# Edge groups as two halves of 256, with f32r one-hot products and a third bank in attention

## What was changed

Groups still hold 512 edges, but each half of 256 lies in one tile of targets, so padding is less and 83 groups remain. Each half has its own accumulator and its own addition. The feature sums use two f32r parts in place of three bf16 parts, and ScalarE builds 5 of every 16 one-hots. All records are blanked by one early transfer, and the ranking comes before the features. The target expansion uses two f32r parts in place of three bf16 parts, with the one-hot copied twice (f32r and bf16). In attention the transposes go to three banks in six turns, the last inside the mixing.

```diff
-GROUPS = (EDGES + TILES * (GROUP - 1)) // GROUP
-GROUPS += -GROUPS % SLOTS
-FULL = -(-EDGES // GROUP)
+PART = GROUP // 2
+GROUPS = -(-((EDGES + TILES * (PART - 1)) // PART) // 2)
...
+def in_tiles(rows):
+
+    return rows.rearrange("(h p t) c -> p h t c", p=P, t=SUB // 2)
...
-        parts = [sb(f"attr_parts{b}", [EP, 3, CHUNK, EA96], BF16) for b in range(2)]
+        parts = [sb(f"attr_parts{b}", [EP, 2, CHUNK, EA96], F32R) for b in range(2)]
-        hot = [sb(f"other_hot{f}", [EP, COLS], BF16) for f in range(CHUNK)]
+        hot = [sb(f"other_hot{f}", [EP, COLS], F32R) for f in range(HOTS)]
+        apart = sb("apart", [EP, COLS], F16)
...
-                    for b in range(TILES):
-                        group = sp.value_load(last_group[0:1, b:b + 1], min_val=0, max_val=GROUPS - 1)
-
-                        sp.wait_ge(blanked, 16 * (b + 1))
-                        sp.dma_start(k.records[bass.ds(group * GROUP, GROUP), :].rearrange("(p t) c -> p (t c)", p=P),
-                                     empty).then_inc(blanked, 16)
...
+                act.wait_ge(blank_ready, 1)
+                act.dma_start(k.records.rearrange("(g p t) c -> p g (t c)", p=P, t=SUB),
+                              blank[:].rearrange("p t c -> p (t c)")[:, None, :].broadcast_to([P, GROUPS, SUB * REC])
+                              ).then_inc(blanked, 16)
...
+                    for i, f in enumerate(ACT_HOTS):
...
+                        nc.scalar.activation(apart[:], k.node[0:EP, :], ACT.Abs, bias=other_c[n.two][:, f:f + 1],
+                                             scale=-1.0).then_inc(apart_ready, 1)
...
+                        nc.scalar.activation(hot[f % HOTS][:], apart[:], ACT.Relu, bias=k.ones[0:EP, 0:1], scale=-1.0
+                                             ).then_inc(act_hot_ready, 1)
...
-                use_features(Turn(0, 0, SLOTS, chunks))
...
-                use_features(Turn(0, 1, SLOTS, chunks))
...
                 def fill(n):
                     add_keys(n)
-                    if n.reaches(2):
-                        use_features(n)
-
-                over_chunks(dve, fill)
+                    use_features(n)
+
+                over_chunks(dve, fill, place_groups)
...
                             for c, (c0, cw) in enumerate(CHUNKS):
-                                last = nc.tensor.matmul(ps[n.two][:, c, 0:cw], key_hot[n.two][:, t], other_hot[t][:, c0:c0 + cw],
-                                                        start=t == 0, stop=t == SUB - 1)
+                                last = nc.tensor.matmul(ps[half][:, c, 0:cw], key_hot[n.two][:, t], other_hot[t][:, c0:c0 + cw],
+                                                        start=t % 2 == 0, stop=t % 2 == 1)
...
-                            if t == SUB - 2 and near(-1).exists():
-                                add(near(-1))
+                            if t > 0 and near(-1).exists():
+                                add(near(-1), t - 1)
...
-                    for j in range(3):
+                    for j in range(2):
                         last = nc.tensor.matmul(ps_target[t % 2], hot_t[n.two][:, t * P:(t + 1) * P],
-                                                k.p1_parts[:, bass.ds(row_tile * (3 * 384) + j * 384, 384)],
-                                                start=j == 0, stop=j == 2)
+                                                k.p1_parts[:, bass.ds(row_tile * (2 * 384) + j * 384, 384)],
+                                                start=j == 0, stop=j == 1)
...
-                    s.activation(hot_t[n.two][:], ps_hot, ACT.Copy).then_inc(hot_copied, 1)
+                    s.activation(hot_t[n.two][:], ps_hot, ACT.Copy)
+                    s.activation(hot_tb[n.two][:], ps_hot, ACT.Copy).then_inc(hot_copied, 1)
...
-        ps_sum = [k.psum[:, 4 + b] for b in range(2)]
+        ps_sum = [k.psum[:, 4 + b] for b in range(4)]
...
-                        if t == 2 and near(-1).exists():
-                            add(near(-1))
+                        if t % 2 == 0 and near(-1).exists():
+                            add(near(-1), t // 2)
...
+        turns = ((0, 4, 0, -1), (4, 4, 1, -2), (8, 3, 2, None), (11, 4, 0, 0), (15, 4, 1, 1), (19, 1, 0, 3))
+        loads_a_pair = len(turns)
...
-        ps_t = [k.psum[:, 5 + b] for b in range(2)]
+        ps_t = [k.psum[:, 5], k.psum[:, 6], k.psum[:, 7]]
...
-                        turn(*pair(0))
-                        mix(*pair(0))
+                        for l in range(loads_a_pair - 1):
+                            turn(*pair(0), l)
+                        for c in range(TILES):
+                            if c == TILES - 3:
+                                turn(*pair(0), loads_a_pair - 1)
+                            mix(*pair(0), c)
```

More of the change, by code:

```diff
@@ L39 @@
 CHUNK = 16
+HOTS = 8
+ACT_HOTS = tuple(range(2, CHUNK, 3))
+DVE_HOTS = tuple(f for f in range(CHUNK) if f not in ACT_HOTS)
 EA96, EA32, EA4 = 96, 32, 4
@@ L125, in at, with groups_in @@
         step(lambda d: Turn(rnd, slot + d, slots, count))
+    whole = count // slots - 1
     for g in range(-ahead, peeled * slots):
         at(0, g)
-    with engine.Fori(peeled, count // slots - 1) as i:
+    with engine.Fori(peeled, whole) as i:
         for slot in range(slots):
             at(i, slot)
-    for g in range(count - slots, count + behind):
+    for g in range(whole * slots, count + behind):
         at(0, g)
+def groups_in(slot):
+    return len(range(slot, GROUPS, SLOTS))
+def in_tiles(rows):
+    return rows.rearrange("(h p t) c -> p h t c", p=P, t=SUB // 2)
 def over_groups(engine, step, ahead, behind):
@@ L232, in fetch @@
                     sp.dma_start(stage[b][:, :, C_SH:C_OTHER], ea4[:, at]).then_inc(ends_in[b], 16)
[L234 to L240, removed]
-                    for b in range(TILES):
-                        group = sp.value_load(last_group[0:1, b:b + 1], min_val=0, max_val=GROUPS - 1)
-                        sp.wait_ge(blanked, 16 * (b + 1))
-                        sp.dma_start(k.records[bass.ds(group * GROUP, GROUP), :].rearrange("(p t) c -> p (t c)", p=P),
-                                     empty).then_inc(blanked, 16)
[L248 to L253, removed]
+                over_chunks(sp, fetch)
             @block.gpsimd
@@ L296, in add_up @@
                 def add_up(n):
-                    pe.wait_ge(split_dve, 2 * n.g + 2)
+                    pe.wait_ge(split_dve, n.g + 1)
                     for f in range(CHUNK):
-                        pe.wait_ge(hot_ready, n.g * CHUNK + f + 1)
-                        for j in range(3):
+                        if f in ACT_HOTS:
+                            pe.wait_ge(act_hot_ready, n.g * len(ACT_HOTS) + ACT_HOTS.index(f) + 1)
+                        else:
+                            pe.wait_ge(hot_ready, n.g * len(DVE_HOTS) + DVE_HOTS.index(f) + 1)
+                        for j in range(2):
                             for c0, cw in CHUNKS:
-                                mm = nc.tensor.matmul(ps_sums[:, c0:c0 + cw], parts[n.two][:, j, f], hot[f][:, c0:c0 + cw],
+                                mm = nc.tensor.matmul(ps_sums[:, c0:c0 + cw], parts[n.two][:, j, f], hot[f % HOTS][:, c0:c0 + cw],
                                                       start=n.fixed and n.g == 0 and f == 0 and j == 0,
-                                                      stop=n.fixed and n.g == chunks - 1 and f == CHUNK - 1 and j == 2)
+                                                      stop=n.fixed and n.g == chunks - 1 and f == CHUNK - 1 and j == 1)
                         mm.then_inc(hot_used, 1)
-                over_chunks(pe, add_up, sum_totals)
+                sum_totals()
+                over_chunks(pe, add_up)
             @block.scalar
@@ L353, in use_features @@
                     dve.wait_ge(features_in[n.slot], 16 * n.round + 16)
[L354 to L360, removed]
+                    dve.wait_ge(split_act, n.g + 1)
+                    v.tensor_tensor(part[:, 1], wide[n.slot][:], part[:, 0].bitcast(F32), ALU.subtract
+                                    ).then_inc(split_dve, 1)
                     dve.wait_ge(picked, n.g + 1)
[L362 to L366, removed]
+                    for f in DVE_HOTS:
+                        if n.reaches(1) or f >= HOTS:
+                            dve.wait_ge(hot_used, n.g * CHUNK + f - HOTS + 1)
+                        v.tensor_scalar(hot[f % HOTS][:], k.node[0:EP, :], other[:, f:f + 1], None,
                                         ALU.is_equal).then_inc(hot_ready, 1)
@@ L536, in _ @@
                                 sp.sem_inc(k.sp_ready, 1)
-                            sp.dma_start(record[n.slot][:], k.records[bass.ds(n.g * GROUP, GROUP), :]
-                                         .rearrange("(p t) c -> p t c", p=P)).then_inc(rec_in[n.slot], 16)
+                            sp.dma_start(record[n.slot][:].rearrange("p (h t) c -> p h t c", h=2),
```

(123 more changed lines are left out.)

79 lines of the change are left out of this document (44 added, 35 removed).

## What the kernel has to compute

```python
edge_index = jnp.stack([src, dst])
x = _layernorm(x + _L0_gnn_ref(x, edge_attr_96, edge_index, 1250, ...))       # segment sum of 96 edge features, then an MLP
x = _layernorm(x + _L1_gnn_ref(x, edge_attr_4, edge_attr_32, edge_index, ...))  # messages along edges
x = _layernorm(x + _L2_gnn_ref(x, edge_index, ...))                           # mean of neighbours
x = _layernorm(x + _L3_gnn_ref(x, edge_index, ...))                           # 2 layers, 8 heads
...
# in _L0: agg = segment_sum(edge_feat, dst, n_nodes)
# in _L1, per edge, with edge_dst, edge_src = edge_index:
ip1 = jnp.einsum('eum,eum->eu', p1[edge_dst], p1[edge_src]) / 3.0
w = ssp(edge_attr @ W_f1) @ W_f2 * (ssp(s0 @ W_s1) @ W_s2)
out = jax.ops.segment_sum(edge_feat, edge_dst, num_segments=N)
# in _L3: softmax over the edges of a target, per head
```

## Baseline

| what | value |
|---|---|
| time, median of 3 (lowest to highest) | 4280.23 us (4279.01 to 4285.22) |
| profiled execution: time, span | 4282.65 us, 4280.9 us |
| TensorE busy in the span | 3726.6 us, 87% |
| VectorE busy | 2383.0 us, 56% |
| ScalarE busy | 1804.6 us, 42% |
| GpSimd busy | 1909.4 us, 45% |
| moved to and from memory | 365.63 MB, mean 85 GB/s |

### Its profile

The page is one execution under the profiler, slowest core; times in us unless marked ns, Lnnn a source line. Parts: engine busy times, 40 slices in busy tenths (PEclk is TensorE's granted clock), DMA queues, the critical chain, the costliest instruction groups (busy, mean ns, idle before and its releaser), DMA issues. The chain is left out here.

```text
span 4280.9 us, 64999 instructions
## 1 busy us (share of the span) xinstructions
PE 3726.6 (87%) x19522; PEld 2469.6 (58%) x19523; DVE 2383.0 (56%) x4238; ACT 1804.6 (42%) x3558; POOL 1909.4 (45%) x1967
## 2 busy tenths in 40 slices
PE   7999929999817999979999999976979998899984
PEld 4666614444514777747777777753545775457762
DVE  6344415555453999968888888854222344224345
ACT  1110105555412555546666666631014663036631
POOL 1888875444312666649999999920000000000001
PEclk9999969999956999989999999988999999999997
DMA  3222222121312666685555555522101000000000
GB/s 91 53 48 49 51 43 59 35 59 33 119 32 73 205 197 198 195 173 160 160 158 158 160 160 157 158 96 97 38 1 49 25 19 1 20 19 20 25 1 24
DMA packets 332609, 365.63 MB, mean 85 GB/s; under 512 B 127765, under 2 KB 272273, under 8 KB 332218
## 3 DMA queue, kind: packets, MB, share of 16 engines
q0 software_dynamic: 60928, 168.30, 15.0%
q1 hardware_dynamic: 253606, 176.95, 14.6%
q10 hardware_dynamic: 17940, 18.58, 1.3%
HBM read 312.07 MB, written 51.28 MB: 85 GB/s over the span
## 5 line engine op out<-in xcount | busy, mean ns | idle before, releaser
L302 PE MATMUL psum<-other_hot,attr_parts 125*96 125x512 bf16 (+1 forms) x2880 | 523.9, 345 | 44.1 <-DVE other_hot L366 44.1
L1626 PEld LDWEIGHTS psum<-message,scaled 128*128 128x128 f32 x2112 | 401.5, 190 | 206.2 <-issue 169.8
L282 POOL DMA_INDIRECT records<-stage,index x320 | 440.0, 1375 | 180.1 <-issue 180.1
L1626 PE MATMUL psum<-message,scaled 128*128 128x256 f32 x2112 | 514.3, 380 | 0.0
L302 PEld LDWEIGHTS psum<-other_hot,attr_parts 125*96 125x96 bf16 x2880 | 341.1, 123 | 225.9 <-DVE attr_parts L360 31.8
L1589 POOL TENSOR_SCALAR mhot<-lane,rec_m 128x128 bf16<-128x128 f16 x352 | 465.3, 1322 | 12.3
L1658 ACT ACTIVATE scaled<-mhot,rec_m 128x128 f32<-128x128 bf16 x1408 | 445.3, 390 | 2.2 <-POOL mhot L1589 2.2
L1579 POOL DMA_INDIRECT xsrc<-xs_d,rec_m x352 | 365.8, 1039 | 101.6 <-issue 64.9
L1290 POOL DMA_INDIRECT source<-p_d,rec_h x352 | 334.0, 949 | 170.0 <-issue 79.3
L1624 PE MATMUL psum<-message,scaled 128*128 128x512 f32 x704 | 359.8, 592 | 0.0
L1647 ACT ACTIVATE left<-psum 128x512 f32<-128x512 f32 x352 | 210.1, 597 | 322.6 <-PE psum L1611 322.6
(11 more groups left out here) (289 smaller groups left out, 6467.5 us busy)
## 6 DMA issues: line engine op xcount, KB each, us to landing
stack<-stack_d SPq DMA_DIRECT2D x352, 128.0 KB, 3.7
stack_d<-parts SPq DMA_DIRECT2D x176, 128.0 KB, 2.0
features<-in_edge_attr SPq DMA_DIRECT2D x20, 750.0 KB
near_by<-by_target_d SPq DMA_DIRECT2D x20, 640.0 KB, 4.0
w<-in_L_gnn_W SPq DMA_DIRECT2D x24, 512.0 KB, 4.2
record<-records SPq DMA_DIRECT2D x88, 80.0 KB
rec_h<-records SPq DMA_DIRECT2D x88, 80.0 KB
rec_m<-records SPq DMA_DIRECT2D x88, 80.0 KB
```

The source lines that it names most:

```text
L282: nc.gpsimd.indirect_dma_start(k.records[:, :], bass.IndirectOffsetOnAxis(ap=index[b][:, f:f + 1], axis=0), stage[b][:, f, :], None).then_ ...
L302: mm = nc.tensor.matmul(ps_sums[:, c0:c0 + cw], parts[n.two][:, j, f], hot[f][:, c0:c0 + cw], start=n.fixed and n.g == 0 and f == 0 and j ...
L1626: last = nc.tensor.matmul(by_kind[:, 0:2 + m:1 + m], scaled[t][:, 1 + m], message[t][:, 4 + m:8:3 - m], start=False, stop=t == SUB - 1 and ...
```

## A guess before measuring

Five stages run in sequence, each with its own bound (GpSimd's scatters, VectorE or TensorE among them); stage gains, with -8 for the table split, sum to -183 us, 4097 us. Predicted 4095 us, range 4020 to 4165 us.

## Timing with the edit

Change in run time: -4.5%.

The changed kernel took 4088.97 us (median of 4, 4086.14 to 4093.42) against 4281.07 us for the kernel before on the same chip: a ratio of 0.9551, 95% interval 0.9535 to 0.9568. The profiled execution's span is 4086.5 us.

The account below looks back on a forecast made before the run.

Parts of the forecast that it names:

- Sort: First stage: GpSimd's scatters keep their pace but begin near 50 us instead of 87.96 us, as blanks go first: -40 us.
- The rival: Sort: four-byte one-hots slow GpSimd's scatters to 2.4 us, 320 costing about 225 us more, ending near 4320 us; slower: chance 0.05.
- Counting: Counting stage: 5 of 88 groups go, but VectorE adds twice per group: about -8 us.
- Hidden: Hidden stage: fewer f32r passes leave VectorE as bound near 5.35 us per group, 83 groups against 88 at 5.72: -45 us.
- That deduction: Hidden stage: the second one-hot copy on ScalarE takes some of the gain back, from -55 to -45 us.
- The estimate that an f32r pass streams as fast as a bf16 one: TensorE's f32r passes: one column per cycle, as for bf16; bounded at 0.40 us per 512 columns.
- Messages: Messages stage: TensorE full at 10.42 us per group, five groups fewer, second addition within VectorE's 16% idle time: -52 us.
- Attention: Attention: transposes wait 75.6 us for ScalarE's copies; a third bank helps, late exponentials leave less than half: -30 us.

## Review

### Why the prediction was right, and where a term was off

The kernel went from 4281.07 to 4088.97 us, and 4095 us had been forecast. The main cause is that 83 groups are walked where there were 88: with five blank groups put back, and nothing else changed, the kernel took 4195.17 us, 106.2 us more. The three other parts are about equal: with the target expansion back in three bf16 passes the kernel took 33.0 us more, with attention's transposes back in two banks and five turns 33.0 us more, and with the first scatter held back to its old time 32.5 us more. Against these stand the second additions per group, put at about 15 us in the counting stage. The sum, 106.2 + 33.0 + 33.0 + 32.5 - 15 = 190 us, is close to the measured 192 us. It takes the parts as independent, which no run tested. That the total came out within 6 us of the forecast is in part luck, since not every stage's term held.

**Sort: an earlier start, not a lighter TensorE. Right.** The step said that GpSimd keeps its pace and that the gain, 40 us, is the earlier start of the scatters. GpSimd's 320 scatters run without a gap but the 0.30 us of their issue, 1.70 us apart against 1.68 us before, from 45.71 us instead of 87.96 us. The pace takes 6 us of these 42.3 us back, and the stage gave 36.3 us. With the sums in three bf16 passes and all one-hots on VectorE again the sort ended only 2.8 us later, although TensorE was full; with the scatters held to 87.65 us it ended within 1 us of its old end. So TensorE's 95% there before, 101.93 of 107 us, only came near GpSimd's pace, and TensorE was not the last to finish. The rival, that four-byte one-hots would slow the scatters to 2.4 us, fell: a VectorE one-hot did go from 0.578 to 0.936 us, but 220 are left of 320, and a scatter is busy 1.394 us in the mean, where it was 1.375 us. With the one-hots back in bf16 it was 1.402 us, so this small rise does not go with the four-byte values.

What the first scatter waits for now seems to be the blanking itself: its one transfer is issued at 3.2 us and lands 39.5 us later, 3.0 us before that scatter. With five more groups to blank it took 41.3 us, and the first scatter left at 47.27 us. What the early blanking and the early ranking each bring was not tried apart.

**Counting: two additions per group cost less than five groups bring. Right in sum.** The stage came out 7.4 us shorter, with 8 forecast. The step gave no size to either of its two terms, so the sum is no check on them, and both are larger: five groups put back cost 22.4 us, and with 88 groups and two additions each the stage took 15.0 us more than the kernel before. That is put down to the further additions, 1.49 us each, most of which fit into idle time.

**Hidden: the gain was forecast too small.** The step said that two f32r passes for three bf16 ones make TensorE's work shorter, that VectorE then bounds a group near 5.35 us where it took 5.72 us, and that a second copy of the one-hot on ScalarE takes some of that back: 45 us. The stage gave 58.9 us. The step's own product was wrong, too: 88 x 5.72 - 83 x 5.35 is 59 us, not 55 us, so that it took off 14 us for the copy and not 10. That deduction is what failed: a third such copy lengthened the stage by only 3.8 us, so the second can hardly have cost as much. That 59 us meets the 58.9 us is luck, as its period did not come out: it is 5.46 us, and the periods alone give 88 x 5.72 - 83 x 5.46 = 50 us.

The bound before was TensorE, as the step said: back in three bf16 passes it was busy 200 of 200 us again, with a period of 5.73 us (38 passes per group, 1327 in 200 us), and the stage took 501.4 us. So the f32r passes, with the second copy that they need, are worth 26.7 us, and the smaller number of groups the other 32.2 us. That VectorE is the bound now is not shown: it is busy 97% of the time, but TensorE is busy 98%, and no run made the work of either shorter from there. The estimate that an f32r pass streams as fast as a bf16 one was too fast. TensorE's timeline has these passes before (six and three in a row) and after (four):

```profile
1600.36 1.14 PE L1317 MATMUL psum<-p_parts,hot_t 128*128 x6
...
1602.43 0.65 PE L1317 MATMUL psum<-p_parts,hot_t 128*128 x3
...
1555.56 0.97 PE L1338 MATMUL psum<-p_parts,hot_t 128*128 x4 [0.45 <-issue]
```

Three more bf16 passes take 0.49 us more, 0.16 us each. Four f32r passes do the work of six bf16 ones in 0.97 us instead of 1.14 us: that saves 0.17 us, where two passes fewer at the bf16 rate would have saved 0.32 us.

A group saved is worth 32.2 / 5 = 6.4 us here, more than a period of 5.72 us, and a blank one put back cost 34.6 / 5 = 6.9 us. Only some of the groups that were saved had been blank: the edges that the reference draws at its default seed fill 83 of the 88 groups before and 161 of the 166 halves after, so that five blank groups became two and a half. Putting five blank groups back thus shows what blank ones cost, and not quite what the saved ones did.

**Messages: five periods. Right.** TensorE was full before and is full after at 10.4 us per group. With five groups put back the changed kernel's stage took 951.1 us, the kernel before 951.2 us, so the second addition lies wholly in VectorE's idle time.

**Attention: the size was right, by luck in part.** The step read 75.6 us of waiting for ScalarE's copies and kept less than half, since ScalarE's exponentials would then hold TensorE back. The 75.6 us were idle time of the weight loads, which overlaps matmuls still in the array: in front of the same transposes the weight loads idled 110.8 us, the matmuls 39.8 us, 37.7 us of it on the copies. The two layers gained 29.4 us. The exponentials hold TensorE back hardly at all: they end all of the 4.5 us of idle time that are left there, and TensorE is busy 289.82 of 290 us where it had been busy 291.70 of 310 us. So a reading that was too large and a deduction that was too large met at 30 us. The third bank and the new order of the turns were not tried apart.

### What to carry to other kernels

A stage with two engines near 100% has one that ends it: hold back the start of one chain, or lighten the other, and see which moves the end. A group of work costs its period only where the groups are alike; see what padding costs by putting blank groups back, and count how many blank ones a change really saves. For a wait of TensorE, read the idle time of the matmuls, not that of the weight loads, and before charging a stage for added work, look whether that engine has idle time in it.

### What the runs showed of the hardware

Blank groups are dear in the hidden stage. With five more of them in the changed kernel, this window near the stage's end shows the DMA share at 0.87, where the middle of the stage has 0.70, fewer bytes moved (164 GB/s against some 210), and all engines less busy:

```profile
1750.00:1800.00 50.00, 46.55 (x284) 36.61 (x284) 45.31 (x121) 30.81 (x68) 27.64 (x30) 0.96 0.87 164
```

The kernel before has the same sign near the end of its stage, a share of 0.80 where its middle has 0.68, but there TensorE stayed full:

```profile
1800.00:1850.00 50.00, 50.00 (x336) 36.54 (x336) 46.43 (x125) 27.77 (x61) 30.32 (x32) 1.00 0.80 171
```

All 128 indices of a gather in a blank group name the same row of the table. Whether that is why they keep the transfers busy longer was not tried.

In the changed kernel a scatter is busy 1.18 us at the end of the sort, when VectorE has stopped, and 1.394 us in the mean of the stage. The Trainium skill, GPSIMD Engine Reference, section Key points, says that GpSimd shares its interfaces to on-chip memory with VectorE and that they contend in some of VectorE's modes; the two durations agree with that, but TensorE and ScalarE have stopped by then as well and the DMA share is down to 0.12 from 0.28, and no run took VectorE's work alone away.

With fewer passes TensorE is busy 81.22 of 107 us in the sort and its granted clock there is 0.87 of full in the mean, where it was 1.00 with 101.93 us. The clock has two levels, 1.2 and 2.4 GHz, so TensorE spent part of that stretch at the lower one. The Trainium skill, TensorE: Matmul & The Clock Gate, section What's actually happening, describes this as a gate that follows how busy the array has been. The lower clock cost nothing here, since GpSimd ends the stage: with the sums back in three bf16 passes the clock was 1.00 in the mean, and the sort ended no earlier.
